# A two-layer fp32 decoder on eight cores: row-tiled self-attention scores, values in two halves, one load queue at the start, GpSimd's subtractions reordered around the norms

## The chip, the cores and the metric

The kernel runs on the 8 cores of one Trainium2 chip, one batch row for each core, with the same program and the same weights on all of them and no communication. The metric is the device time in microseconds (us) of the slowest core; lower is better. Engines are called by their short names: PE (TensorE, matrix products), DVE (VectorE), ACT (ScalarE), POOL (GpSimd), SP (SyncE, which here only issues transfers).

## The reference, cut to what matters

```python
def reference(x, ctx_768, mask, ...):                    # x (8, 100, 256), ctx (8, 361, 192), all float32
    x = x + self_attention(layernorm(x), L0)             # 16 heads of 16, no mask, no output projection
    x = x + cross_attention(layernorm(x), ctx, mask, L0) # 16 heads of 16, with output projection
    x = x + moe(layernorm(x), L0)                        # shared 512 wide, and 16 experts of 64, 4 of 16 by groups
    x = x + self_attention(layernorm(x), L1)             # causal, biases, output projection
    x = x + single_head_cross_attention(layernorm(x), ctx, L1)
    x = x + moe(layernorm(x), L1)                        # 8 experts of 704, 2 of 8
    return x
# self attention of one head h:  softmax(q_h k_h^T / 4) v_h
```

Both feed-forward blocks are computed for all experts, and the router's weights multiply the hidden values.

## The kernel before, in words

Each core keeps its 100 rows of x in the on-chip memory. The five engines each run one list of instructions in order, written out by hand, and wait for each other on semaphores. There is no planner: the order in each engine's block is the order of the work, and a waiting instruction holds up everything that stands behind it on its engine. A core goes through six sub-layers: self attention 0, cross attention 0, feed-forward 0, self attention 1, cross attention 1, feed-forward 1. Each begins with `layer_norm` (DVE lines 652 to 681; POOL computes the inverse deviation in `inverse_deviation`, L344, when it comes to it in its list; PE turns the result over at L1009, ACT and DVE copy the two halves out at L447 and L681) and ends when DVE adds to x and raises `x_done`.

The loads. SP (L281 to L336) issues x, the context `ctx`, the cross attention's weights, the mask and the first chunk of feed-forward 0's weights (1.5 MB) one after another; ACT issues the first attention's weights `wqkv0`, the identity, the head mask `hmask` and the causal mask (L433 to L436). Later SP copies the cross attention's rounded keys into a stacked layout (L305) and issues the other weight chunks (L294). Feed-forward 1 has 16 chunks of 1.1 MB, of which 8 stay in place and 8 are loaded over them as soon as the products with the old ones are done.

The weights of the feed-forward blocks are split in two parts that PE multiplies at full rate: ACT rounds a piece of a chunk (`round_weights`, L451, instructions at L457), and POOL subtracts the rounded piece from the raw one (`rests`, L361, at L371); DVE takes three pieces of feed-forward 1 inside feed-forward 0 (`DVE_STAGE2`, L249, at L687) and one of each late chunk. Where ACT has four roundings between self attention 0 and the next thing that is asked of it (L504), they wait for the landing of the whole first chunk.

Self attention (PE L1032, ACT L460, DVE L695). PE computes four projections, the keys and queries of heads 0 to 7 and of heads 8 to 15, each 128 rows (8 heads of 16) by 100. The score product of four heads is one product over all 128 rows: the queries of 8 heads against a staged copy of the keys, `kst`, in which each head's block of 100 columns keeps only the 16 rows of that head and zeros elsewhere (`stage_keys`: DVE for heads 0 to 7, POOL for 8 to 15 from a copy `k1`). So a group of four heads is one product of 128 rows by 400 columns (L1051), in layer 1 after a product that puts the causal mask in (L1050). DVE takes the maximum and subtracts (`softmax`, L711), ACT exponentiates, PE turns (L1059), ACT evacuates, PE multiplies by the values (L1066) with a column of ones for the sums, and after the fourth group DVE takes the reciprocals and multiplies (L739, L742) over all 16 heads at once. `keep_warm` (L1004) are products on zeros whose result nobody reads; they keep PE busy where it would wait.

Cross attention 1 has its query weights folded into the keys: `query_keys` (L1295) and a row `rowX` from the query bias (L1301, evacuated by ACT in `x1_query_keys`). Before, the row stands ahead of `layer_norm(3)` on PE, and the second `query_keys` after self attention 1.

## Time and profile before

| | |
|---|---|
| median of 3 runs (lowest, highest) | 157.2 us (156.1, 157.58) |
| the profiled execution, its own time | 155.69 us |
| span of its slowest core (core 6), and of all eight | 153.9 us, 151.0 to 153.9 |
| PE busy | 138.3 us (90%), 934 products |
| PE weight loads | 110.7 us (72%) |
| POOL busy | 106.1 us (69%) |
| ACT busy | 94.6 us (61%) |
| DVE busy | 85.4 us (55%) |
| DMA | 27.84 MB, mean 181 GB/s |

The profile is of one execution on the slowest of its cores, core 6; the span is from the first to the last instruction, and the run's time has 1.8 us around it (155.69 - 153.9). PE busy at 90% does not mean that PE bounds the kernel: part of it is work on zeros, part runs at a low clock, and in a pipelined engine a product counts as busy while it drains. A share of busy time is a mean over stages with different limits, so what follows goes by stages, by each engine's instructions in order of time. Lines L1 to L1426 are those of the kernel before.

### The profile page before, as it was taken

The page shows a single profiled execution, that of the slowest core. Times are in us where ns is not written, and L with a number is a line of the kernel's source. Part 1 is how long each engine was busy: PE and PEld are TensorE (multiplying, and loading weights), DVE is VectorE, ACT ScalarE, POOL GpSimd, SP SyncE. Part 2 cuts the span into 40 slices and gives each one's busy share as a digit, 9 for nine tenths or more (in the row PEclk, how much of TensorE's full clock was granted, in tenths as well). Part 3 has the DMA queues.
Part 4 walks back from the last instruction along what each step waited for, and adds up shares of the span by engine and source line. Part 5 has one row for each costly group of instructions (what it writes and reads, how often), then busy time and mean ns, then how long its engine had stood idle before and what let it go on. Part 6 is the DMA issues. An engine that isn't in the chain of part 4 may idle for free.

```text
span 153.9 us, 2714 instructions; the slowest of 8 cores (151.0 to 153.9 us)
## 1 busy us (share of the span) xinstructions
PE 138.3 (90%) x934; PEld 110.7 (72%) x938; DVE 85.4 (55%) x231; ACT 94.6 (61%) x204; POOL 106.1 (69%) x100
## 2 busy tenths in 40 slices
PE   6199999999997998989999878999999699989992
PEld 2086685856864676856685544799999599979992
DVE  0425728699864646996751625534434489735231
ACT  2112676599997598967866572453554999754230
POOL 1306126699849999809999572999087699999800
PEclk9956999999999999999999999999999999999999
DMA  4896725999951999989300000004699999800000
GB/s 97 234 269 201 299 77 139 318 260 295 313 179 32 332 328 355 353 299 403 156 4 0 0 0 0 4 0 122 227 357 305 322 312 317 298 0 0 0 4 27
DMA packets 6429, 27.84 MB, mean 181 GB/s; under 512 B 1692, under 2 KB 3024, under 8 KB 4496
## 3 DMA queue, kind: packets, MB, share of 16 engines
q1 hardware_dynamic: 5874, 26.77, 52.4%
q10 hardware_dynamic: 542, 0.90, 2.4%
q8 instruction: 8, 0.13, 0.3%
q14 instruction: 5, 0.04, 0.1%
HBM read 26.82 MB, written 0.10 MB: 175 GB/s over the span
## 4 chain that ended last, share of the span: by engine, by line
PE 59%; DMA 21%; DVE 9%; issue 4%; ACT 3%; POOL 0%; ACTq 0%; SPq 0%; DVEq 0%
DMA w_raw<-ffn_in 17%; PE ps L1227 8%; PE ps L1228 7%; PE ps L1229 7%; DMA ident<-ident_in 4%; PE ps L1051 4%; PE ps L1019 4%; PE ps L1066 3%; PE ps L1165 3%; PE ps L1059 2%; PE ps L1004 2%; PE ps L1185 2%; PE ps L1295 2%; PE ps L1009 2%; PE ps L1257 2%
## 5 line engine op out<-in xcount | busy, mean ns | idle before, releaser
L371 POOL TENSOR_TENSOR w_rest<-w_raw,w_rounded 128x512 fp32r<-128x512 f32 (+2 forms) x55 | 88.5, 1641 | 13.5 <-ACT w_rounded L457 13.3
L457 ACT ACTIVATE w_rounded<-w_raw 128x704 fp32r<-128x704 f32 (+2 forms) x64 | 44.6, 744 | 8.6 <-DMA w_raw<-ffn_in 8.6
L1227 PE MATMUL ps<-w_rounded,xh 128*100 128x352 f32 (+1 forms) x76 | 25.6, 336 | 0.0
L1228 PE MATMUL ps<-w_rest,xh 128*100 128x352 f32 (+1 forms) x76 | 25.4, 334 | 0.0
L1229 PE MATMUL ps<-w_rounded,xl 128*100 128x352 f32 (+1 forms) x76 | 25.3, 333 | 0.0
L1227 PE MATMUL ps<-w_rounded,hiddenTh 128*100 128x256 f32 x56 | 17.0, 303 | 3.1 <-DVE hiddenTl L946 3.1
L936 DVE SCALAR_TENSOR_TENSOR hidden<-sg,comb,ps 100x352 f32<-100x352 f32 x16 | 9.3, 578 | 15.0 <-PE ps L1229 9.8
L1228 PE MATMUL ps<-w_rest,hiddenTh 128*100 128x256 f32 x56 | 15.8, 281 | 0.0
L1229 PE MATMUL ps<-w_rounded,hiddenTl 128*100 128x256 f32 x56 | 15.6, 279 | 0.0
L687 DVE TENSOR_TENSOR w_rest<-w_raw,w_rounded 128x704 fp32r<-128x704 f32 (+1 forms) x11 | 14.3, 1309 | 0.0
L346 POOL TENSOR_TENSOR rstd<-veps,mhalf 100x1 f32<-100x1 f32 x6 | 3.3, 554 | 15.7 <-DVE veps L661 15.7
L946 DVE TENSOR_TENSOR hiddenTl<-ps,hiddenTh 128x300 fp32r<-128x300 f32 (+2 forms) x19 | 8.8, 462 | 9.5 <-ACT hiddenTh L562 9.2
L1229 PEld LDWEIGHTS ps<-w_rounded,xl 128*100 128x100 f32 x76 | 12.5, 164 | 0.8
L1228 PEld LDWEIGHTS ps<-w_rest,xh 128*100 128x100 f32 x76 | 12.5, 165 | 0.7
L1227 PEld LDWEIGHTS ps<-w_rounded,xh 128*100 128x100 f32 x76 | 12.5, 164 | 0.7
L553 ACT ACTIVATE sg<-ps 100x352 f32<-100x352 f32 (+1 forms) x17 | 8.0, 468 | 7.9 <-PE ps L1229 7.9
L1227 PEld LDWEIGHTS ps<-w_rounded,hiddenTh 128*100 128x100 f32 x56 | 9.2, 164 | 4.0 <-DVE hiddenTl L946 3.9
L562 ACT ACTIVATE hiddenTh<-ps 128x300 fp32r<-128x300 f32 (+2 forms) x19 | 7.8, 409 | 5.3 <-PE ps L1257 5.3
L1004 PE MATMUL ps<-idle 128*128 128x512 bf16 x29 | 9.7, 451 | 1.3 <-DVE idle L753 1.2
L527 ACT ACTIVATE pX<-pX,mx 100x361 f32<-100x361 f32 x16 | 9.5, 598 | 0.5 <-DVE mx L784 0.5
L1228 PEld LDWEIGHTS ps<-w_rest,hiddenTh 128*100 128x100 f32 x56 | 9.3, 166 | 0.0
L1229 PEld LDWEIGHTS ps<-w_rounded,hiddenTl 128*100 128x100 f32 x56 | 9.2, 165 | 0.0
(182 smaller groups left out, 260.4 us busy)
## 6 DMA issues: line engine op xcount, KB each, us to landing
w_raw<-ffn_in SPq DMA_DIRECT2D x12, 1088.0 KB, 8.0
w_raw<-ffn_in SPq DMA_DIRECT2D x3, 1536.0 KB, 9.4
w_raw<-ffn_in SPq DMA_DIRECT2D x4, 960.0 KB, 6.9
wqkv<-wqkv_in ACTq DMA_DIRECT2D x1, 768.0 KB, 6.4
wqkv<-wqkv_in SPq DMA_DIRECT2D x1, 768.0 KB
wq<-wq_in SPq DMA_DIRECT2D x1, 512.0 KB
wo<-wo_in SPq DMA_DIRECT2D x1, 512.0 KB
wkv<-wkv_in SPq DMA_DIRECT2D x1, 384.0 KB, 9.3
```

What stands on the lines that cost most here:

```text
L371: pool.tensor_tensor(rest[f][s][:, cols], raw[f][s][:, cols], rounded[f][s][:, cols].bitcast(F32), ALU.subtract).then_inc(weights[f].rest_ ...
L457: act.activation(rounded[f][s][:, cols], raw[f][s][:, cols], ACT.Copy).then_inc(weights[f].rounded, 1)
L527: act.activation(pX[:, h % RING, 0:S], pX[:, h % RING, 0:S], ACT.Exp, scale=-1.0, bias=mx[:, h:h + 1], accum_out=sm[:, h:h + 1]).then_inc( ...
L553: act.activation(gate if f == 0 and c > 0 else sg[c % len(sg)][:, 0:F.W], gate, ACT.Silu).then_inc(q.silu, 1)
L562: act.activation(hiddenTh[c % 2][:, 0:n, :], ps[:, turned_bank(f, c), 0:n * T], ACT.Copy).then_inc(q.hT, 1)
L687: dve.tensor_tensor(rest[1][s][:, cols], raw[1][s][:, cols], rounded[1][s][:, cols].bitcast(F32), ALU.subtract) \
L936: dve.scalar_tensor_tensor(h, sg[c % len(sg)][:, 0:F.W], comb[:, e:e + 1], up, ALU.mult, ALU.mult) \
L946: dve.tensor_tensor(hiddenTl[c % 2][:, 0:n, :], ps[:, turned_bank(f, c), 0:n * T].rearrange("p (b t) -> p b t", b=n), hiddenTh[c % 2][:, 0 ...
L1004: pe.matmul(ps[:, bank, :], idle[:, 0:128], idle[:], start=True, stop=True)
L1227: pe.matmul(out, lh, rh, start=start, stop=False)
L1228: pe.matmul(out, lh, rl, start=False, stop=False)
L1229: return pe.matmul(out, ll, rh, start=False, stop=stop)
```

## The change

- Scores. `kst` becomes 128 rows by 2 by 100 for each half of the heads: even heads in one block, odd heads in the other (`parity`, made by DVE from `hmask`), so that 32 rows hold one pair of heads. Each half's scores are four products of 32 rows by 200 columns, each on its own rows of the array and into its own bank (0 to 3); the first half's scores lie in columns 0 to 199 and the second half's in 200 to 399. DVE stages all keys itself with two instructions of 200 columns in place of two of 400; POOL's two of 400 and ACT's copy `k1` go.
- Order in self attention on PE: three projections, the first half's scores, the fourth projection, the values, then the second half's scores. In layer 1 the causal mask is put into the four banks ahead of `layer_norm(3)`, once.
- Values in two halves of eight heads, in two banks (7 and 2); reciprocal, product, and in layer 0 the addition to x, are done by half. In layer 1 the turning, the copy and the output projection too go by half.
- The row from the query bias (L1301) goes from ahead of `layer_norm(3)` to after self attention 1, and ACT's copy of it with it.
- Loads. `wqkv0` is issued by SP right behind x, then SP waits for x to land, and then issues the rest as before, with the causal mask ahead of the first chunk; ACT keeps the identity and `hmask`.
- POOL. `DVE_STAGE2` goes: its three pieces are POOL's. The first piece stands behind `inverse_deviation(1)` in place of ahead of it, one piece goes from ahead of `inverse_deviation(2)` to behind it, and one more stands ahead of `inverse_deviation(3)`; three instead of two stand ahead of `inverse_deviation(5)`, and eight instead of seven behind it.
- Cross attention 0: the last groups' turned reciprocal comes earlier on DVE; PE's projections of the first two groups move from heads 13 and 14 to head 14 and to after the third group's values. Banks are renumbered, and the numbers of `keep_warm` change.

```diff
         @block.sync
             sp.dma_start(x[:], x_in).then_inc(ld.x, 16)
+            sp.dma_start(wqkv0[:], wqkv0_in).then_inc(ld.w0, 16)
+            sp.wait_ge(ld.x, 16)
             sp.dma_start(ctx[:, :, 0:S], ctx_in).then_inc(ld.kv0, 16)
...
             sp.dma_start(mask[:], mask_in.partition_broadcast(T)).then_inc(ld.x0, 16)
+            sp.dma_start(causal[:], causal_in).then_inc(ld.const, 16)
         @block.gpsimd
-            stage_keys(0)
...
-            rests(0, own[0][:1])
             inverse_deviation(1)
-            rests(0, own[0][1:3])
+            rests(0, own[0][:3])
...
-            rests(0, own[0][9:11])
+            rests(0, own[0][9:10])
             inverse_deviation(2)
-            rests(0, own[0][11:])
-            rests(1, own[1][:4])
+            rests(0, own[0][10:])
+            rests(1, own[1][:5])
             inverse_deviation(3)
-            rests(1, own[1][4:6])
-            stage_keys(1)
+            rests(1, own[1][5:7])
...
-            rests(1, own[1][6:12])
+            rests(1, own[1][7:13])
...
-            rests(1, own[1][12:14])
+            rests(1, own[1][13:16])
             inverse_deviation(5)
-            rests(1, own[1][14:])
+            rests(1, own[1][16:])
         @block.scalar
-            act.dma_start(wqkv0[:], wqkv0_in).then_inc(ld.w0, 16)
             act.dma_start(ident[:], ident_in).then_inc(ld.ident, 16)
             act.dma_start(hmask[:], hmask_in).then_inc(ld.hmask, 16)
-            act.dma_start(causal[:], causal_in).then_inc(ld.const, 16)
...
             turned_x(3)
-            x1_query_keys(1)
             round_weights(1, 2)
             act.wait_ge(scaled.biases, 1)
             self_attention(1)
+            for k in range(KD):
+                act.wait_ge(att[1].aT_mm, k + 1)
+                act.activation(attnT[:, k, :], ps[:, 5, T * k:T * k + T], ACT.Copy).then_inc(att[1].aT_evac, 1)
             round_weights(1, 1)
-            act.wait_ge(att[1].aT_mm, 1)
-            act.activation(attnT[:], ps[:, 5, 0:KD * T], ACT.Copy).then_inc(att[1].aT_evac, 1)
+            x1_query_keys(1)
             round_weights(1, 3)
         @block.vector
+                def stage_keys(m):
+                    dve.wait_ge(a.qk_mm, 2 * m + 1)
+                    keys = ps[:, PROJECTED[2 * m], 0:T].unsqueeze(1).broadcast_to([128, 2, T])
+                    heads = parity[:].unsqueeze(2).broadcast_to([128, 2, T])
+                    if s == 0:
+                        dve.tensor_tensor(kst[:, m], keys, heads, ALU.mult).then_inc(a.staged, 1)
...
+                for half in range(2):
...
+                    dve.wait_ge(a.pv_mm, 2 * half + 2)
+                    dve.reciprocal(rinv[:, heads], o[:, :, HD]).then_inc(a.rec, 1)
+                    dve.wait_ge(a.rec, half + 1)
+                    dve.tensor_tensor(attended, o[:, :, 0:HD], rinv[:, heads].unsqueeze(2).broadcast_to([T, HPK, HD]), ALU.mult) \
+                        .then_inc(a.o_done, 1)
...
                     turned_rest(1)
-                    for c, j in DVE_STAGE2[:1]:
-                        weight_rest(c, j)
                     turned_rest(2)
-                    for c, j in DVE_STAGE2[1:]:
-                        weight_rest(c, j)
         @block.tensor
+                def scores(m, pair):
+                    pe.wait_ge(a.staged, m + 1)
                     pe.wait_ge(a.q_evac, m + 1)
+                    if m == 1:
+                        pe.wait_ge(a.sub, pair + 1)
+                    for i in (2 * pair, 2 * pair + 1):
+                        rows = slice(32 * i, 32 * i + 32)
+                        pe.matmul(ps[0:T, i, 2 * T * m:2 * T * m + 2 * T], qT[rows, m, :], kst[rows, m].rearrange("p two t -> p (two t)"),
+                                  start=s == 0, stop=True, skip_group_check=True).then_inc(a.s_mm, 1)
...
+                for u in range(3):
+                    projection(u)
+                scores(0, 0)
+                scores(0, 1)
+                projection(3)
...
+                scores(1, 0)
                 turn(0)
+                scores(1, 1)
...
             query_keys(0, 4)
+            layer_norm(3)
+            keep_warm(2, 5)
+            turned_x(3)
+            self_attention(1, [lambda: keep_warm(2, 7), lambda: keep_warm(2, 4), lambda: keep_warm(2, 4), lambda: keep_warm(1, 4)])
             for k in range(KD):
                 last = pe.matmul(ps[0:1, 3, 0:S], bqkx[:, 0, k:k + 1], kX[:, k, :], start=k == 0, stop=k == KD - 1)
             last.then_inc(x1.m_mm, 1)
+            query_keys(1, 0)
+            context_values(1, 4, wkvx).then_inc(x1.v_mm, 1)
```

## Rows read from the trace of the kernel before

**Rows 1.** Span and mean granted clock of two cores.
```profile
core 6: 153.9 us, clock 0.978
core 7: 151.0 us, clock 0.989
```

**Rows 2.** Core 6, ACT in order of time: start, us, operation, idle before.
```profile
21.49 2.17 ACT L457 ACTIVATE w_rounded<-w_raw 128x512 fp32r<-128x512 f32 x4
23.90 0.47 ACT L500 ACTIVATE kTh<-ps 128x362 fp32r<-128x362 f32 x1 [0.24 <-PE ps L1103]
```

**Rows 3.** Core 6, SP's issues in order of time: start, us of issuing.
```profile
4.70 0.34 SPq L294 DMA_DIRECT2D w_raw<-ffn_in  x1
```

**Rows 4.** Core 6, line 294 in the first 20 us.
```profile
DMA to landing us min/median/max: 16.5/16.5/16.5
```

**Rows 5.** Core 6, DVE in order of time, self attention 0's end and norm 1.
```profile
23.35 0.42 DVE L746 TENSOR_TENSOR x<-x,ps 100x256 f32<-100x256 f32 x1
...
25.08 0.52 DVE L692 TENSOR_TENSOR kTl<-ps,kTh 128x362 fp32r<-128x362 f32 x1
```

**Rows 6.** Core 6, PE in order of time, to the queries of cross attention 0.
```profile
7.56 0.60 PE L1009 MATMUL ps<-ident,xn 100*128 100x100 f32 x2 [3.15 <-DMA ident<-ident_in]
...
8.80 3.58 PE L1019 MATMUL ps<-xnT,wqkv 128*128 128x100 f32 x16
...
23.70 1.89 PE L1029 MATMUL ps<-wkv,ctx 96*128 96x256 f32 x8
...
26.93 2.00 PE L1019 MATMUL ps<-xnT,wq 128*128 128x100 f32 x16
```

**Rows 7.** Core 7, PE, DVE and SP in order of time, one line of each.
```profile
7.56 2.00 PE L1019 MATMUL ps<-xnT,wqkv 128*128 128x100 f32 x16
...
19.60 0.42 DVE L746 TENSOR_TENSOR x<-x,ps 100x256 f32<-100x256 f32 x1
...
4.34 0.52 SPq L294 DMA_DIRECT2D w_raw<-ffn_in  x1
```

**Rows 8.** Core 7, line 294 in the first 20 us.
```profile
DMA to landing us min/median/max: 13.2/13.2/13.2
```

**Rows 9.** Core 6 by stretches: busy PE PEld DVE ACT POOL, PE clock, DMA, GB/s.
```profile
8.00:10.00 2.00, 2.00 (x9) 1.58 (x8) 0.26 (x1) 0.25 (x1) 0.00 (x0) 0.50 0.88 240
```

**Rows 10.** Core 6, PE in order of time, the last two groups' values.
```profile
44.18 1.52 PE L1185 MATMUL ps<-pXT,vS 128*32 128x100 f32 x48
```

**Rows 11.** Core 6, ACT, DVE and PE in order of time, feed-forward 0.
```profile
58.35 0.79 ACT L457 ACTIVATE w_rounded<-w_raw 128x704 fp32r<-128x704 f32 x1 [0.82 <-DMA w_raw<-ffn_in]
...
63.35 2.23 DVE L687 TENSOR_TENSOR w_rest<-w_raw,w_rounded 128x704 fp32r<-128x704 f32 x1
...
66.13 0.36 PE L1227 MATMUL ps<-w_rounded,hiddenTh 128*100 128x256 f32 x1 [0.98 <-DVE hiddenTl L946]
```

**Rows 12.** Core 6, PE, ACT and DVE in order of time, self attention 1.
```profile
71.14 1.11 PE L1019 MATMUL ps<-xnT,wqkv 128*128 128x100 f32 x8
...
73.18 0.84 PE L1051 MATMUL ps<-kst,qT 128*100 128x400 f32 x2
...
73.42 1.98 ACT L457 ACTIVATE w_rounded<-w_raw 128x704 fp32r<-128x704 f32 x3
...
82.09 0.26 DVE L739 RECIPROCAL rinv<-ps 100x16 f32<-100x16 f32 x1 [3.08 <-PE ps L1066]
...
84.90 0.42 DVE L750 TENSOR_TENSOR x<-x,ps 100x256 f32<-100x256 f32 x1 [2.09 <-PE ps L1318]
```

**Rows 13.** Core 6, PE in order of time, the bias row and cross attention 1's scores.
```profile
68.91 1.38 PE L1301 MATMUL ps<-kX,bqkx 128*1 128x361 f32 x4
...
88.46 1.43 PE L1331 MATMUL ps<-mX,xnT 128*100 128x361 f32 x4 [0.45 <-DVE xnT L681]
```

**Rows 14.** Core 6, POOL in order of time, feed-forward 1.
```profile
95.81 12.06 POOL L371 TENSOR_TENSOR w_rest<-w_raw,w_rounded 128x768 fp32r<-128x768 f32 x7
111.71 2.10 POOL L371 TENSOR_TENSOR w_rest<-w_raw,w_rounded 128x704 fp32r<-128x704 f32 x1 [3.84 <-ACT w_rounded L457]
```

More of the change, by code:

```diff
@@ L718, in softmax @@
                         .then_inc(a.sub, 1)
                 if s == 0:
-                    dve.wait_ge(ld.hmask, 16)
-                for g in range(GROUPS // 2):
-                    stage_keys(g)
+                    dve.wait_ge(scaled.parity, 1)
+                for m in range(KD):
+                    stage_keys(m)
                 softmax(0)
@@ L1065, in values @@
                         h = HG * g + j
-                        last = pe.matmul(ps[0:T, 7, h * (HD + 1):(h + 1) * (HD + 1)], pT[:, h, :], V[:, h, :], start=True, stop=True)
+                        i = h % HPK
+                        last = pe.matmul(ps[0:T, ATTENDED[h // HPK], i * (HD + 1):(i + 1) * (HD + 1)], pT[:, h, :], V[:, h, :],
+                                         start=True, stop=True)
                     last.then_inc(a.pv_mm, 1)
-                if s == 1:
-                    pe.wait_ge(pool_made.causal, 2)
-                scores(0)
-                scores(1)
+                for u in range(3):
[3 more added lines that the diff above has]
+                projection(3)
                 for k in range(KD):
@@ L1289, in _ @@
             pe.wait_ge(ld.l1, 16 * L1_LOADS)
+            pe.wait_ge(pool_made.causal, 2)
+            for bank in range(BANKS):
+                pe.matmul(ps[0:T, bank, 0:HG * T], identR[:], causalR[:].rearrange("p h t -> p (h t)"), start=True, stop=True)
             def query_keys(m, bank):
```

157 lines of the change are left out of this document (68 added, 89 removed).

## The prediction, on record before the changed kernel ran

> **What bounds the kernel now.** I read the spans of the cores first: all eight end within 3 us, core 6 last [rows 1], so core 6 is the one to follow. The chain of waits for core 6 is mostly PE, so a gain must come from places where PE waits, runs slowly, or does what can go. I then went through each engine in order of time, stage by stage. Three things are to be seen.
>
> First, the start. PE waits 3.15 us for the identity, works at half clock [rows 6, 8] (granted clock 0.50, the 1.2 GHz level), and needs 3.58 us for 16 projection products which take 2.00 at the full clock, both on core 7 [rows 7] and later on core 6 [rows 6]. x is complete at 23.35 + 0.42 = 23.8 us [rows 5]. On core 7, at full clock, the same stage takes 19.60 - 7.56 = 12.0 us from first projection to the addition [rows 7]; on core 6 it takes 23.35 - 8.80 = 14.6.
>
> Second, a hidden limit close behind it. The first 1.5 MB weight chunk is issued at 4.70 [rows 3] and lands 16.5 us later [rows 4], at 21.2. ACT's four roundings, which need the whole chunk, start at 21.49 [rows 2], just behind. ACT's list puts them ahead of the rounding of the second half of the keys, and DVE's rest of these keys stands ahead of the second norm's result. So whatever self attention 0 gains, the second norm can't come out sooner than the chunk allows. On core 7 the chunk lands at 4.34 + 13.2 = 17.5 [rows 7, 9].
>
> Third, feed-forward 0: DVE spends 2.23 us on a weight rest between two things PE needs, and PE idles 0.98 us [rows 11]. Feed-forward 1 is a third of the time; PE is busy nearly throughout, and the change does not touch its products.
>
> **The change part by part**, for core 6; minus is a gain.
>
> *Start and self attention 0.* Before the roundings everything gets faster: the identity leads ACT's queue, x has no 0.77 MB beside it, the projections start sooner (core 6's wait of 3.15 us bounds that gain), and 12.0 us at full clock in place of 14.6. x would be ready by about 19 or sooner. Now the chunk decides. From its landing: roundings 2.17, keys 0.47 [rows 2], then what now runs from DVE's rest of the keys to the queries' projections, 26.93 - 25.08 = 1.85 [rows 5, 6]; sum 4.5, plus 0.1 to start. With the chunk at 21.2 the projections start at 25.8 in place of 26.93: **-1.1**. When does it land? SP now waits for x and issues the chunk behind the causal mask. The wait holds up all of SP's issues behind it (context, keys' and values' weights, queries' and output weights, mask, causal mask, chunk), at most until x is there. The bytes ahead of the chunk are the same, and core 6 was moving 240 GB/s with all it had at 8 to 10 us [rows 8], so I keep 21.2. Bounds: 17.5 as on core 7, a gain of 1.1 + 3.7 = 4.8; later by as much as the issue is put off, x's landing and two more issues, 2.6 us by my estimate from the issue at 4.70 [rows 3], a loss of 1.5. The Trainium skill, DMA: Bandwidth & Descriptors, "Issuing engines are not separate DMA queues", says that loads from SP and ACT run on the same 16 engines and that spreading them saves only issue time. By that rule the one queue moves the landing neither way, and the sum stays.
>
> The waiting has a price of its own. PE's last filler there, the context's values, ends at 23.70 + 1.89 = 25.6 [rows 6], 1.8 us after x. If that work ends by 21, and the turning of the norm, some 1.2 us ahead of projections (8.80 - 7.56) [rows 6], can't start before 24.6, PE idles 3.6 us or more. A wait of 3.15 us [rows 6] was followed by the 0.50 clock [rows 8]. So the queries' 16 products then take up to 3.58 in place of 2.00. Bounds 0 and 1.6; I take **+1.3**, near the upper, because the idle is longer than the one that the rows show.
>
> *Cross attention 0.* The second group's projection now stands between the third and fourth groups' values, where PE runs 48 products in 1.52 us without a pause [rows 10]; its slot at head 13 stays empty. Two more products of 256 columns there, **+0.3** (bounds 0 and 0.4). The turned reciprocal has cover either way: 0.
>
> *Feed-forward 0.* The three rests leave DVE: PE's 0.98 idle goes, **-1.0**. The other waits stay: ACT waits 0.82 for the chunk from memory at 58.35 [rows 11], which was issued on x's completion, so one piece fewer ahead of POOL's `inverse_deviation(2)` gives nothing on this core. POOL gets three more pieces of 12.06/7 = 1.7 us [rows 14], 5.2 us, and loses its two staging instructions. After the fifth norm it has eight pieces, 13.8 us from 95.8, done at 109.6, and only at 111.71 does it get its next one after 3.84 us of idle [rows 14]. So the cover is that idle; gone, each piece would cost 1.7. Bounds 0 and +1.7, taken 0.
>
> *Self attention 1.* Scores: two products of four heads took 2 x 0.84 busy, or 1.3 us for a half [rows 12]; four row tiles take between a quarter and all of this. Neither end decides. The fourth projection now stands behind the first scores, so ACT's second query copy comes at 2.7 us after the start, then three roundings of 1.98 together [rows 12] ahead of the first exponential, at 4.8; it was at 73.42 + 1.98 - 71.14 = 4.2 [rows 12]. So the exponentials start 0.5 later, and from there PE's turnings, values and seven idle products (three before) fill PE's time; the fourth group's values end some 0.6 later than now. What is gained lies in the tail: from 82.09 to 84.90 it is 2.8 [rows 12], and with the first half turned and projected beside the fourth group's values about 1.9, by my estimate. Sum **-0.3** (bounds -1.0, if the idle products only fill waits, and +0.6). A rule speaks against the tiles. First the row: 24 column-tiled products of 100 columns take 1.52/2 = 0.76 us [rows 10], while untiled ones take 2.00/16 = 0.125 each [rows 6], 3.0 for 24; four at a time is 0.75, so 0.01 is left for going in and out of tiling. The Trainium skill, TensorEngine Tiling (Array Packing), "Key Properties", says that a change of tiling mode drains the engine; by the row that drain is at most 0.1, by the rule some more for each of four changes, which the bound of +0.6 holds.
>
> *Around norms 3 and 4.* The causal mask's four products go to where PE waits for norm 3; the bias row, 1.38 busy and 1.3 us from start to start [rows 13], leaves that place and lands behind self attention 1. There PE already has all the work it can hide: it reaches cross attention 1's scores 88.46 - 84.90 = 3.56 us after the addition [rows 12, 13], with the row ahead of it 4.8. ACT's three roundings come between the row's copy and the last keys' copy, ending at about the same time. **+1.3** (bounds +0.3 and +1.4), and -0.1 before norm 3.
>
> Sum: -1.1 + 1.3 + 0.3 - 1.0 - 0.3 + 1.3 - 0.1 = **+0.4 us**. The profiled execution took 155.69 us in all, so 156.1; the median of the runs shown stands 1.5 above it, so 157.2 + 0.4 = **157.6 us**.
>
> **The rivals.**
> (a) The clock holds while PE waits for the chunk: without the 1.3 the sum is -0.9, 156.3 us. For it, core 7 had the full clock at its first projections after a shorter wait [rows 7]; against it, rows 6 and 8. Chance 0.15.
> (b) The chunk lands early on every core, as on core 7 [rows 7, 9], because the first loads no longer compete: -4.8, no clock loss; the other terms give +0.2, in all -4.6, or 152.6; halfway, with the chunk at 19, 154.1. For it, cores with the same bytes differ by 3.7 us; against it, nothing in the change takes bytes away. Chance 0.25, worth 153.4, the mean of the two.
> (c) Slower: SP's wait for x puts off the chunk's landing by the whole 2.6 us. Then the second norm comes 1.5 later than now, and the clock term stays: 157.6 + 2.6 = 160.2. It decides from a landing after 22.3 on the slowest core. For it, the chunk is the last in the queue; against it, the engines had work queued all along. Chance 0.15.
> (d) The change doesn't do what it says: row tiles run one after another. As argued the scores' time decides nowhere, so 157.6 to 158.2. Chance 0.05. The forecast itself has 0.40.
>
> **How the numbers follow.** Most likely 157.6 us, its own range 156.0 to 159.2 by the bounds of the terms. The range goes into (b) and (c): 153.4 to 160.0. A measurement of this kernel tells 1% (1.6 us) from no change. Faster by over 1%: (b) and the low ends of (a) and the forecast, 0.25 + 0.10 = 0.35. Slower by over 1%: (c) and the high end of the forecast, 0.15 + 0.05 = 0.20. Within: 0.45.
>
> **What would show it.** In the profile after, on a slow core: ACT waits at its first rounding for the chunk, and self attention 0's addition is done well before; PE has idle time ahead of norm 1's turning and a granted clock near 0.5 behind it. The 0.98 before feed-forward 0's last products is gone. In self attention 1 the first exponential follows three roundings; the tail from reciprocal to addition is under 2 us. Cross attention 1's scores start about 4.8 us after the addition. POOL still waits for ACT before its first late piece. Wrong would be: no wait for the chunk, or a wait of POOL's that PE feels.

## The result, and the profile of the changed kernel

The changed kernel takes 166.3 us (median of 4 runs, 164.7 to 168.2), the kernel before 156.7 in the same comparison: a ratio of 1.063, 95% interval 1.042 to 1.083. The forecast was 157.6 with a range of 153.4 to 160.0: it expected a change too small to see, and the kernel is 6% slower. Medians here and below are of all executions, while ratios leave out slow ones, in which one half of the chip runs longer at a lower clock or the time stands well above the fastest; since the long clock falls of these kernels can put an execution among those, a ratio can lie below what the median says.

The profiled execution took 165.4 us. Its eight cores no longer end together. The view of the cores gives span and mean granted clock of each:

```profile
core 2: 149.7 us, clock 1.000
core 3: 163.3 us, clock 0.937
core 5: 147.6 us, clock 1.000
core 6: 153.7 us, clock 0.978
core 7: 160.5 us, clock 0.935
```

Core 6, on which the prediction was built [rows 1], is 0.2 us faster than before, and core 5 is 4.5 us faster than its 152.1. But the time is that of the slowest core, and that is now one whose TensorE clock fell for long. Before, core 6 at 153.9 us ended last, at a mean clock of 0.978 like others that fell briefly.

VectorE's first instruction of each norm cuts the span into stages. By its start on each core, in us, lowest and highest of the eight:

| stage | before | changed |
|---|---|---|
| norm 0 starts at | 4.6 to 5.5 | 3.2 to 4.3 |
| norm 0 to 1 (self attention 0) | 15.4 to 18.7 | 15.0 to 20.3 |
| norm 1 to 2 (cross attention 0) | 23.5 to 24.1 | 24.5 to 32.1 |
| norm 2 to 3 (feed-forward 0) | 20.8 to 21.5 | 17.9 to 19.3 |
| norm 3 to 4 (self attention 1) | 17.1 to 18.3 | 18.0 to 23.9 |
| norm 4 to 5 (cross attention 1) | 9.0 | 10.5 to 11.7 |
| norm 5 to the last addition | 55.0 to 57.0 | 54.6 to 56.0 |

Three stages have a long upper end; the two that set the slowest core come first. **Self attention 1** takes 18.0 us on cores 2, 5 and 6 and 22.7 to 23.9 on the other five. Two-microsecond stretches of core 3 (length, then busy us of PE, of its weight loads PEld, of DVE, ACT and POOL, then granted clock, DMA share and GB/s) show why:

```profile
76.00:78.00 2.00, 2.00 (x14) 1.28 (x12) 1.93 (x4) 1.20 (x3) 2.00 (x3) 1.00 0.95 404
78.00:80.00 2.00, 0.64 (x8) 0.37 (x6) 1.58 (x4) 1.88 (x4) 2.00 (x2) 1.00 0.16 65
80.00:82.00 2.00, 2.00 (x10) 1.00 (x10) 1.00 (x2) 0.93 (x2) 2.00 (x2) 0.52 0.00 0
86.00:88.00 2.00, 2.00 (x12) 1.50 (x11) 0.50 (x2) 0.00 (x1) 0.37 (x1) 0.50 0.00 0
92.00:94.00 2.00, 2.00 (x7) 0.85 (x6) 0.00 (x0) 0.93 (x2) 0.00 (x0) 0.56 0.00 0
```

From 80 to 93 us the granted clock is 0.50 (the 1.2 GHz level), though PE is busy throughout. Before, three cores had a fall of 2 to 4 us as this stage began, and none a longer one. PE on core 3 in order of time, at the point where it falls:

```profile
77.56 0.58 PE L1043 MATMUL ps<-kst,qT 32*100 32x200 f32 x4
79.50 0.55 PE L1051 MATMUL ps<-ident,P 100*100 100x100 f32 x4 [1.36 <-ACT P L464]
...
82.33 1.40 PE L1059 MATMUL ps<-V,pT 100*100 100x17 f32 x8
```

and on core 5, whose clock held:

```profile
68.88 0.58 PE L1043 MATMUL ps<-kst,qT 32*100 32x200 f32 x4
70.81 0.55 PE L1051 MATMUL ps<-ident,P 100*100 100x100 f32 x4 [1.35 <-ACT P L464]
...
72.60 0.80 PE L1059 MATMUL ps<-V,pT 100*100 100x17 f32 x8
```

Order and wait are the same. PE does the row-tiled score products (the profile counts each of these products twice, so x4 are two), then waits 1.36 us for the first exponential, which ScalarE gives only after three roundings. The same roundings stood there before, but there PE still had the mask's and the score products of three groups to do and came to its first turning without a wait (72.94 to 76.42 us on core 6). One core loses the clock and the other doesn't; where it is lost, eight value products take 1.40 us instead of 0.80. So two causes were possible, the wait or the tiles, and each could be tested.

**Cross attention 0** takes 24.5 us on four cores, 26.3 to 32.1 on the others. On core 3, ScalarE in order of time has the wait that answers to [rows 2]:

```profile
24.45 2.19 ACT L449 ACTIVATE w_rounded<-w_raw 128x512 fp32r<-128x512 f32 x4 [7.03 <-DMA w_raw<-ffn_in]
```

The chunk is issued there at 7.8 us, against 4.13 on the same core before, and lands 16.7 us later (the view holds this issue and the next one; the longer landing is this one's):

```profile
L300 SPq DMA_DIRECT2D w_raw<-ffn_in x2: 498/537/576, 7.8 to 18.9; - x2
...
DMA to landing us min/median/max: 11.0/13.8/16.7
```

PE waits 6.46 us for norm 1, and what follows runs at half clock (first a PE line in order of time, then a stretch of core 3):

```profile
27.88 0.69 PE L1002 MATMUL ps<-ident,xn 100*128 100x100 f32 x2 [6.46 <-DVE xn L658]
29.26 3.39 PE L1012 MATMUL ps<-xnT,wq 128*128 128x100 f32 x16
```

```profile
28.00:30.00 2.00, 2.00 (x8) 1.69 (x9) 0.34 (x2) 0.77 (x2) 0.88 (x1) 0.50 0.43 106
```

Cores 4 and 7 have the same wait, of 4.50 and 2.49 us, and the same fall. Core 6 has neither: its 26.3 us hold 1.81 us of idle PE ahead of the output projection for which the profile shows nothing waited for.

**The start** gains less than the earlier norm 0 promises. The attention's weights, now behind x in one queue, are waited for on every core, 0.34 to 2.85 us, longest on core 1:

```profile
9.44 2.86 PE L1012 MATMUL ps<-xnT,wqkv 128*128 128x100 f32 x12 [2.85 <-DMA wqkv<-wqkv_in]
```

The first projections start at 7.4 to 9.4 us, against 7.6 to 8.9 before. This is the third long end: cores 1 and 6, whose clock fell there for about 7 us, need 20.3 and 19.1 us from norm 0 to norm 1.

Core 3 against itself before, last addition 160.5 instead of 148.1: start -0.4, self attention 0 -2.0, cross attention 0 +8.6, feed-forward 0 -1.7, self attention 1 +6.8, cross attention 1 +1.5, feed-forward 1 -0.5; in all +12.3.

**Feed-forward 0** gained more than forecast. On core 5 before, VectorE in order of time (the core 6 row of [rows 11] is one of its kind):

```profile
59.95 3.19 DVE L687 TENSOR_TENSOR w_rest<-w_raw,w_rounded 128x704 fp32r<-128x704 f32 x1
63.07 0.56 DVE L946 TENSOR_TENSOR hiddenTl<-ps,hiddenTh 128x400 fp32r<-128x400 f32 x1
63.55 1.74 DVE L687 TENSOR_TENSOR w_rest<-w_raw,w_rounded 128x704 fp32r<-128x704 f32 x2
```

and GpSimd beside it:

```profile
57.79 4.60 POOL L371 TENSOR_TENSOR w_rest<-w_raw,w_rounded 128x704 fp32r<-128x704 f32 x3
```

A rest of 704 columns takes 3.19 us, or 0.87 for each of the next two, and the rests of the turned hidden values stand between. The slow one ends at 63.14, 0.75 us after GpSimd's three rests (57.79 + 4.60 = 62.39), so it looks like one instruction that waited for them. With VectorE's rests gone, cores 0, 2, 5 and 6 do the stage in 17.9 us.

### The profile page after: what moved, and what is told of

The parts are those of the page before. It is cut to its first block, busy times and chain, and to the rows that moved or that the text cites. A ratio compares the mean times of both kernels' runs of the same rounds, so it can differ in the third digit from the quotient of the medians.

```text
span 163.3 us, 2760 instructions; the slowest of 8 cores (147.6 to 163.3 us)
## 1 busy us (share of the span) xinstructions
PE 144.3 (88%) x958; PEld 115.0 (70%) x958; DVE 82.8 (51%) x234; ACT 93.9 (58%) x203; POOL 108.1 (66%) x99
## 4 chain that ended last, share of the span: by engine, by line
PE 55%; DMA 23%; ACT 8%; DVE 6%; issue 3%; SPq 2%; POOL 1%; DVEq 0%; ACTq 0%
DMA w_raw<-ffn_in 21%; PE ps L1241 9%; PE ps L1242 9%; PE ps L1243 9%; PE ps L997 3%; ACT w_rounded L449 3%; PE ps L1012 3%; PE ps L1059 3%; ACT pX L513 2%; PE ps L1271 2%; DMA x<-x_in 2%; PE ps L1051 2%; PE ps L1206 1%; PE ps L1002 1%; PE ps L1198 1%
## 5 line engine op out<-in xcount | busy, mean ns | idle before, releaser
L368 POOL TENSOR_TENSOR w_rest<-w_raw,w_rounded 128x704 fp32r<-128x704 f32 (+2 forms) x58 | 93.5, 1646 | 11.9 <-ACT w_rounded L449 11.8
L997 PE MATMUL ps<-idle 128*128 128x512 bf16 x37 | 14.2, 503 | 1.2 <-DVE idle L745 1.2
L352 POOL TENSOR_TENSOR rstd<-veps,mhalf 100x1 f32<-100x1 f32 x6 | 3.3, 555 | 17.1 <-DVE veps L648 17.0
L1002 PE MATMUL ps<-ident,xn 100*128 100x100 f32 x12 | 3.2, 319 | 8.7 <-DVE xn L658 8.7
L1002 PEld LDWEIGHTS ps<-ident,xn 100*128 100x128 f32 x12 | 1.7, 147 | 12.3 <-DVE xn L658 9.8
L674 DVE TENSOR_TENSOR w_rest<-w_raw,w_rounded 128x704 fp32r<-128x704 f32 x8 | 10.1, 1262 | 0.0
```

The source lines that it names most:

```text
L368: pool.tensor_tensor(rest[f][s][:, cols], raw[f][s][:, cols], rounded[f][s][:, cols].bitcast(F32), ALU.subtract).then_inc(weights[f].rest_ ...
L674: dve.tensor_tensor(rest[1][s][:, cols], raw[1][s][:, cols], rounded[1][s][:, cols].bitcast(F32), ALU.subtract) \
L997: pe.matmul(ps[:, bank, :], idle[:, 0:128], idle[:], start=True, stop=True)
```

## The experiments

Two theories at first. **W**: TensorE does too little because it waits (for the exponential, behind the roundings). **R**: the row-tiled products are themselves what the clock does not see. In the score products of 128 rows, of 64 rows and on the same 32 rows below, the sums run over other heads than they should; only the times of these kernels are of use. Beside each median I give, over all timed executions, on how many cores the mean clock of the whole span was under 0.95; a short fall gives 0.97 to 0.99, so this counts long ones.

| kernel | median us (runs) | ratio to before, 95% interval | cores under 0.95 |
|---|---|---|---|
| before | 156.7 (19) | 1 | 0 of 152 |
| changed | 166.3 (4) | 1.063 (1.042 to 1.083) | 18 of 32 |
| filler at the wait | 162.6 (4) | 1.035 (1.021 to 1.049) | 6 of 32 |
| roundings behind the exponentials | 162.4 (10) | 1.013 (1.005 to 1.021) | 10 of 80 |
| scores on 128 rows | 157.7 (10) | 1.005 (0.998 to 1.012) | 0 of 80 |
| scores on 64 rows | 163.7 (5) | 1.054 (1.044 to 1.064) | 6 of 40 |
| four tiles on the same 32 rows | 174.6 (6) | 1.122 (1.110 to 1.134) | 36 of 48 |
| fillers in both self attentions | 158.4 (4) | none given | 0 of 32 |
| bias row back | 168.3 (6) | none given | 30 of 48 |

Where median and ratio part, as with the roundings, I rest on the counts.

The kernels were run in several sets, each beside the kernel before and each ratio taken within its set; the sets are on different chips. The changed kernel itself stands in the first set only, but two kernels with its score products lost the clock in two others: the bias row with 30 of 48, and the rest ahead of norm 1 (below) with 13 of 16. In the set of the same 32 rows and of the fillers in both self attentions the kernel before was not free of it: 6 of its 88 core executions were under 0.95, all in two of eleven executions (163.0 and 164.9 us). The fillers in both self attentions and the last two kernels below, all of that set, had 0 of 128 together.

**Filler products at the wait.**

```diff
                 scores(1, 0)
+                if s == 1:
+                    keep_warm(4, 7)
                 turn(0)
```

> The changed kernel with four 512-column filler products (0.30 us each at the full clock) put in self attention 1 into the 1.36 us in which TensorE waits for ScalarE's first exponential. Theory W (the clock falls because TensorE does little around that wait): the granted clock stays 1.00 through self attention 1 on all cores, norm 3 to norm 4 takes 18.0 to 18.5 us everywhere instead of 22.7 to 23.9 on five cores, and the kernel takes about 161.5 us (changed kernel 166.3). Rival R (the row-tiled products are what the clock does not see, with or without fillers): the clock still falls on several cores, 165 to 167. Rival C (chance of a core, nothing to do with this stretch): the fall stays as frequent, 165 to 167.

Measured: 162.6 us. In self attention 1 the clock held on all eight cores, and norm 3 to norm 4 took 17.5 to 18.1 us. That is theory W for this stage. But cores 1 and 5 now stand out with a fall in self attention 0, norm 0 to norm 1 25.0 and 24.5 us, and core 7 waits 5.41 us for the chunk in cross attention 0 (30.6 us, with a fall). PE on core 1 is never idle over 2 us there and still stays at half clock from 8 to 33 us. So filling this wait cures one stage; it doesn't say what in the row-tiled stages brings the fall.

**The first exponential ahead of the roundings.**

```diff
-                if s == 1:
-                    round_weights(1, 3)
                 exp(0)
 ...
                 evac(3)
+                if s == 1:
+                    round_weights(1, 3)
```

> The changed kernel with ScalarE's three weight roundings of self attention 1 moved from ahead of its four exponentials to behind its last PSUM eviction, so that TensorE's wait of 1.36 us for the first exponential goes. Theory W: the clock stays 1.00 in self attention 1, norm 3 to norm 4 is about 17 us (18.0 less the wait, plus up to 0.5 of new wait elsewhere), GpSimd's rests come later without being on the path; about 160.5 us. Rival R: the clock falls as before, and only the 1.4 us of wait goes: 165. Rival P: the roundings, now late, hold up the attention's last steps or feed-forward 1: 161 to 164 with a clock that holds.

Measured: 162.4 us, more than W's 160.5, but the three runs of ten without a long fall took 157.7, 158.0 and 160.0. The wait went: PE on core 3, in order of time, goes from scores to transposes without a gap:

```profile
75.37 0.58 PE L1043 MATMUL ps<-kst,qT 32*100 32x200 f32 x4
75.88 0.55 PE L1051 MATMUL ps<-ident,P 100*100 100x100 f32 x4
```

Norm 3 to norm 4 is 17.2 to 17.8 us on six cores and 18.7 and 18.8 on two whose clock fell for about 3.4 us. Core 1 again has the long fall in self attention 0 (26.6 us from norm 0 to norm 1), and on cores 0, 3, 4 and 7 ScalarE waits 2.7 to 5.0 us for the chunk (28.1 to 30.0 us from norm 1 to norm 2). Both edits repair self attention 1, neither the start.

**The scores on all 128 rows.**

```diff
-                        rows = slice(32 * i, 32 * i + 32)
+                        rows = slice(0, 128)
```

> The changed kernel with each of the score products of both self attentions done on all 128 rows instead of its 32 (same count, same columns; the products then sum over all heads, so the computation is changed). Theory W: the products are not what decides, the clock falls in self attention 1 on about as many cores as in the changed kernel (five of eight in its profile), the rest grows by 0 to 0.6 us a self attention since pairs no longer overlap: 166 to 168. Rival R (row tiles keep too little of the array busy): the clock holds on all cores, norm 3 to norm 4 18.0 to 18.6, 161.5 to 163 us.

Measured: 157.7 us, lower than even R asked, and no core execution of 80 under 0.95. Five cores of the profile have a fall at the start, of 6.8 us at most (core 4, where PE had waited 3.94 us for the attention's weights and norm 0 to norm 1 took 22.6); in self attention 1 none has one. The roundings, the order and the loads are those of the changed kernel. This one part of the change, the rows of a product, carries 8.6 of the 9.6 us by the medians. But with 128 rows PE is also busy longer: all score products together, grouped by line and shape (count, busy us, mean ns), in the profile of 128 rows

```profile
L1043 PE MATMUL ps<-kst,qT 128*100 128x200 f32 x32 | 7.8, 386 | 0.1
```

and in the changed kernel, where pairs overlap,

```profile
L1043 PE MATMUL ps<-kst,qT 32*100 32x200 f32 x32 | 4.3, 387 | 0.1
```

So a rival T came up: the time at work counts, and the tiles merely shorten it.

**64 rows.**

```diff
+                        rows = slice(64 * pair, 64 * pair + 64)
```

> The changed kernel with its score products on 64 rows each (two of them on one half of the rows, so that they follow each other and the two halves overlap less; the products then sum over four heads, so the computation is changed). Theory A (what the clock needs is rows at work, and more of them help): fewer cores lose the clock for 10 us or more than in the changed kernel (18 of 32 core executions have a mean clock under 0.95 there, none of 80 with 128 rows), 158 to 163 us. Rival B (any row tile is as bad as another): 165 to 167, over a third of the cores under 0.95.

Measured: 163.7 us (161.1 to 169.7), 6 of 40 cores: between 32 and 128 rows, as theory A expected, though the time is 0.7 over the range that it gave. In its profile self attention 1 takes 24.9 and 24.0 us on cores 3 and 4 and 18.2 to 18.7 on the rest.

**Four tiles on the same 32 rows.**

```diff
+                        rows = slice(0, 32)
```

> The changed kernel with all four score products of a pair of calls done on the same 32 rows (rows 0 to 31 of queries and keys for each), so that no two overlap: as many product columns, one after the other, as in the run with 128 rows, but a quarter of the array's rows (the heads are then the wrong ones, so the computation is changed). Theory A (rows at work are what the clock needs): TensorE is busy with the score products for about 7.8 us in all as with 128 rows (4.3 in the changed kernel), and yet cores fall below a mean clock of 0.95, a fifth of them or more; 163 to 168 us. Rival T (what counts is the time in which TensorE works; row tiles only shorten it by overlapping): the clock holds as with 128 rows, no core under 0.95, 157.5 to 159.

Measured: 174.6 us, 36 of 48 cores. It is the run that decides. At the full clock, on core 3, PE in order of time, the first four score products (x8) and, later, the wait for the first exponential are

```profile
68.83 1.56 PE L1043 MATMUL ps<-kst,qT 32*100 32x200 f32 x8
...
73.75 0.55 PE L1051 MATMUL ps<-ident,P 100*100 100x100 f32 x4 [1.03 <-ACT P L464]
```

and in the kernel with 128 rows, on core 2,

```profile
66.42 1.57 PE L1043 MATMUL ps<-kst,qT 128*100 128x200 f32 x8
...
71.15 0.55 PE L1051 MATMUL ps<-ident,P 100*100 100x100 f32 x4 [1.20 <-ACT P L464]
```

The products take the same time, and the wait is the shorter one in the kernel that loses the clock (1.02 us on cores 0 and 4, just before they lose it). The one kernel has a mean clock under 0.95 on three cores of four and the other on none; in self attention 1 of the profiles the clock falls on six cores of eight and on none. Rival T is out. What is far off is the size: I expected 163 to 168. Of eight cores of its profile five stay low from about 9 to 36 us, norm 0 to norm 1 28.4 to 29.4 us. Core 0 by stretches:

```profile
8.00:10.00 2.00, 1.59 (x11) 1.62 (x11) 0.53 (x2) 0.20 (x1) 0.00 (x0) 0.78 0.98 260
20.00:22.00 2.00, 2.00 (x7) 1.07 (x6) 1.15 (x2) 0.00 (x0) 0.00 (x0) 0.50 0.00 0
36.00:38.00 2.00, 1.97 (x13) 1.42 (x11) 0.26 (x1) 1.05 (x3) 0.96 (x1) 0.89 0.61 152
```

while core 0 with 128 rows, after a fall of its own at the start, is back within 5 us (PE, length, and the rest as above):

```profile
10.00:12.00 2.00, 2.00 (x14) 1.91 (x13) 0.78 (x3) 0.25 (x1) 0.00 (x0) 0.69 0.99 250
12.00:14.00 2.00, 2.00 (x8) 1.78 (x7) 1.15 (x2) 0.00 (x0) 0.00 (x0) 0.50 0.82 304
14.00:16.00 2.00, 2.00 (x13) 1.76 (x12) 1.57 (x3) 1.22 (x3) 0.00 (x0) 0.96 0.74 222
```

The longest fall of that profile is the 6.8 us named above, after a longer wait for the weights (3.94 us) than any core has here (2.60). So the narrow products do two things: they let the clock fall after a short wait, and they keep it down once it is low.

**Fillers in both self attentions, tiles kept.**

```diff
                 scores(0, 1)
+                if s == 0:
+                    keep_warm(2, 7)
                 projection(3)
 ...
                 scores(1, 0)
+                keep_warm(4 if s == 1 else 2, 7)
                 turn(0)
```

> The changed kernel, row tiles kept, with fillers in both self attentions: four before the first transposes of self attention 1 (as in the first filler run, 162.6 us), and in self attention 0 two behind the first four score products and two ahead of the first transposes. If the row tiles' lost work is what lets the clock fall, fillers give it back in self attention 0 too: falls at the start end after 4 to 8 us instead of up to 25, no core has a mean clock under 0.95, norm 0 to norm 1 16 to 21 us, and the time is 158 to 160. Rival (the long falls at the start come from late weights alone): some cores keep norm 0 to norm 1 at 24 to 26 us, 162 to 164.

Measured: 158.4 us, no core under 0.95, norm 0 to norm 1 16.6 to 21.0 us, no fall in self attention 1. The lost work can be given back as work that computes nothing. The two slowest cores of the profile, 2 and 6, are now those where ScalarE waits 3.85 and 4.49 us for the chunk (29.3 and 29.6 us from norm 1 to norm 2).

**The loads as before, on top of 128 rows.** ScalarE issues the attention weights and the causal mask again, and SyncE doesn't wait for x.

```diff
             sp.dma_start(x[:], x_in).then_inc(ld.x, 16)
-            sp.dma_start(wqkv0[:], wqkv0_in).then_inc(ld.w0, 16)
-            sp.wait_ge(ld.x, 16)
 ...
-            sp.dma_start(causal[:], causal_in).then_inc(ld.const, 16)
```

> The changed kernel with score products on all 128 rows (the computation is changed by that, as in the run of that name), and with the loads as before: attention weights and causal mask on ScalarE's queue, the context not waiting for x. Against the run with full rows alone (157.7). Theory L (the new order of the loads makes the first feed-forward chunk land late and lets norm 0 finish ahead of the weights): norm 0 starts at 4.6 to 5.5 us instead of 3.0 to 3.6, no core waits 2 us or more for the chunk, norm 1 to norm 2 stays 24.5 everywhere, and norm 1 starts no later than now (20 to 22 in the middle of the cores), 156.0 to 157.7. Rival E (the earlier x is worth its 1.4 us): every later point moves back by 1.0 to 1.5 us, 158.5 to 159.5.

Measured: 157.7 us (7 runs), the same as with the new loads. Norm 0 starts at 4.2 to 6.0 us. ScalarE waits at most 1.34 us for the chunk, where the changed kernel waits 2.5, 4.5 and 7.0 on cores 7, 4 and 3, and norm 1 to norm 2 is 24.5 to 24.7 us on all eight. That is theory L, but against its true partner, 128 rows with the new loads, only one core differs: core 5 waited 2.85 us there and took 26.3, the other seven 24.5. The landings of the first chunk say more. In the profiles of the five kernels with the old loads the latest is at 21.2 us; in the nine with the new ones the latest of each is at 21.6 to 22.5, and at 24.4 in the changed kernel. So the new loads put off the latest landing by about 1 us as a rule and by 3 at worst, and this is felt only on a core that is through self attention 0 early. The earlier x is worth nothing in the end, since PE then waits for the weights behind it.

**The rest ahead of norm 1.**

```diff
+            rests(0, own[0][:1])
             inverse_deviation(1)
-            rests(0, own[0][:3])
+            rests(0, own[0][1:3])
```

> The changed kernel with GpSimd's first rest put back ahead of norm 1's deviation, the other two behind it. Theory S (GpSimd, with a rest more behind the norm, comes to its first query staging 0.53 us late, just when VectorE stages its own, and the two exclude each other: 1.61 us for VectorE's two instead of 1.07): the pair takes 1.07 us again on the cores whose chunk lands in time, and norm 1 to norm 2 is 24.0 there instead of 24.5; the time itself stays within the scatter of 164 to 168. Rival: the extra 0.54 comes from something else, 1.61 and 24.5 stay.

Measured: norm 1 to norm 2 is 23.99 us on cores 0, 1 and 7 and 24.02 on core 5 (24.5 before the edit). In the changed kernel, core 2, GpSimd's rests keep it until its first staging, just when VectorE stages (GpSimd, then VectorE, in order of time):

```profile
23.17 2.50 POOL L368 TENSOR_TENSOR w_rest<-w_raw,w_rounded 128x512 fp32r<-128x512 f32 x2
25.61 0.86 POOL L391 TENSOR_TENSOR qmh<-qTh,hmask 128x400 fp32r<-128x400 f32 x1
...
25.37 1.61 DVE L770 TENSOR_TENSOR qml<-qTl,hmask 128x200 fp32r<-128x200 f32 x2
```

and with the edit, core 1:

```profile
27.33 0.85 POOL L392 TENSOR_TENSOR qmh<-qTh,hmask 128x400 fp32r<-128x400 f32 x1 [0.66 <-ACT qTh L508]
...
27.62 1.06 DVE L771 TENSOR_TENSOR qml<-qTl,hmask 128x200 fp32r<-128x200 f32 x2
```

VectorE's second staging takes 0.35 us in both. Its first takes 1.34 us or 0.79: it ends at 26.71 or 28.41, each time 0.24 us after the end of GpSimd's staging (25.61 + 0.86 = 26.47; 27.33 + 0.85 = 28.18). So GpSimd is in its way in both kernels, and the pair takes 1.61 or 1.06 us by how late GpSimd's staging comes. The two exclude each other, and half of the stage's growth from 23.5 to 24.5 is that. The Trainium skill, SBUF — State Buffer, "SBUF: two separate sides", says that VectorE with two SBUF inputs and GpSimd contend for one port pair and that whoever starts first blocks the other for its whole instruction; the two ends right behind GpSimd's agree, as does that of the 3.19 us rest above. The time of this kernel, 168.5 in two runs with 13 of 16 cores under 0.95, says nothing on half a microsecond.

**The bias row back ahead of norm 3.** Its product goes into bank 7 before the norm, ScalarE evicts it there, and the two places behind self attention 1 go.

```diff
             query_keys(0, 4)
+            for k in range(KD):
+                last = pe.matmul(ps[0:1, 7, 0:S], bqkx[:, 0, k:k + 1], kX[:, k, :], start=k == 0, stop=k == KD - 1)
+            last.then_inc(x1.m_mm, 1)
+            pe.wait_ge(x1.m_evac, 2)
             layer_norm(3)
```

> The changed kernel with the bias row (two products of one output row and ScalarE's eviction of it) moved back ahead of norm 3, into a PSUM bank that is free there. By the step of the prediction that costs the move 1.3 us: norm 4 to norm 5 falls from 10.5 us (cores whose clock held) to about 9.2, norm 2 to norm 3 and norm 3 to norm 4 grow by at most 0.3 together, the time falls by about 1.2 us to 165, if the same cores lose their clock in self attention 1. Rival: the row was hidden and the growth of norm 4 to norm 5 has another cause: 10.5 stays, 166.3. The clock in self attention 1 is expected to fall as in the changed kernel by every theory.

Measured: norm 4 to norm 5 falls from 10.5 to 9.0 us, more than the 1.3 of the step; but norm 3 to norm 4 rises from 18.0 to 18.8 where the clock holds, so only some 0.75 of the 1.5 is left. The time, 168.3, is a miss for both theories: more cores lost the clock than in the changed kernel (30 of 48). I didn't settle whether the edit or the scatter between sets of runs is behind that.

**One part alone: the rests given to GpSimd, in the kernel before.**

```diff
-        DVE_STAGE2 = [(2, 0), (2, 1), (2, 2)]
+        DVE_STAGE2 = []
 ...
-            rests(1, own[1][6:12])
+            rests(1, own[1][6:13])
...
```

The later slices move with it, so that three pieces in place of two stand ahead of `inverse_deviation(5)`.

> The kernel before with one part of the change alone: VectorE's three weight rests in feed-forward 0 given to GpSimd, which takes the last of them in self attention 1 and later. Theory D (VectorE's rest there is slow because GpSimd works beside it: 3.19 us for one of 704 columns against 0.87 for each of the next two, and the last two turned rests of hidden stand behind them): norm 2 to norm 3 falls from 21.1 to about 18.2 us on all cores, the clock falls around 64 to 68 us go, and the kernel takes 153.5 to 154.5 us (before 156.7). By the step of the prediction the gain there is 1.0: 155.7. Rival Q (GpSimd's queue, 13 us of rests longer around norm 3, holds up the norm's deviation and its key staging in self attention 1): the gain is given back, 156 to 158.

Measured: 155.5 us (10 runs), ratio 0.994, interval 0.988 to 0.999. Norm 2 to norm 3 is 18.9 to 19.0 us, 2 less than before: more than the 1.0 of my step, less than the 2.9 of theory D. Part of it is lost again, as the rival had it but later: norm 4 to norm 5 is 9.8 instead of 9.0, because GpSimd still had a rest to do when the norm called. VectorE on core 0:

```profile
83.50 0.61 DVE L671 TENSOR_SCALAR xn<-ps,rstd 100x128 f32<-100x128 f32 x2 [1.10 <-POOL rstd L346]
```

**The same with one rest fewer ahead of norm 4** (6 pieces as before).

```diff
-            rests(1, own[1][6:13])
+            rests(1, own[1][6:12])
...
```

Three pieces still stand ahead of `inverse_deviation(5)`; the piece goes behind it.

> The kernel before with VectorE's three rests of feed-forward 0 given to GpSimd, and none of them taken ahead of norm 4 (in the earlier run of this part alone GpSimd came 1.10 us late to norm 4's deviation and norm 4 started 0.8 us later than it could). Expected by the theory of GpSimd's queue: norm 2 to norm 3 19.0 as there, norm 4 to norm 5 9.0 instead of 9.8, 0.7 us below that run (155.5): 154.9, ratio to the kernel before 0.989. Rival: the rests pushed behind norm 5 stall feed-forward 1 (norm 5 to the end over 57 us): 156 to 157.

Measured: 154.3 us (6 runs), ratio 0.985, interval 0.978 to 0.991; norm 4 to norm 5 is back at 9.02 us on all cores, feed-forward 1 55.3 to 56.7. This kernel is 1.5% faster than the kernel before, and so well ahead of the changed one.

**And 13 fillers instead of 8 at the start.**

```diff
-            keep_warm(8, 0)
+            keep_warm(13, 0)
```

> The previous kernel (the kernel before, the rests on GpSimd) with 13 filler products instead of 8 at the start, which cover the 2.9 us in which TensorE waits for norm 0. Theory W: the clock falls of 4 to 8 us at the start go on most cores (they are on 5 of 8 cores of that part's profile), norm 0 to norm 1 falls from 17.0 to 18.0 to 15.4 to 16.5 on them, and the slowest core gains 1 us: 153.9. Rival: x arrives so that the fillers run past norm 0 and cost up to 0.7 us, and the fall comes later in the self attention: 155 to 156.

Measured: 154.3 us, ratio 0.982, interval 0.975 to 0.989: not to be told from the one before. Norm 0 to norm 1 is 16.1 to 17.3 us on six cores, where it was 16.8 to 18.7 on all eight, but two still fall at the start, and three, not one, have a short fall around 50 us. A miss by 0.4 us.

## Why the prediction was wrong

**Self attention 1, "-0.3 (bounds -1.0 and +0.6)", is the step that failed.** I priced the row-tiled products by their own duration alone, found that "neither end decides", and left it. Their price lay in the clock that TensorE is granted: on five cores the stage grew by 4.4 to 6.8 us, each against itself. The 128-row and the same-tile runs show it: products of equal duration, 0 of 80 against 36 of 48 cores. I had priced a clock fall, but only for a wait at the start [rows 6, 9], and never asked in which other stages the change gives PE a wait and less work around it. Where the clock held, the sum came out within its bounds: on core 6 from the first projection to the addition 84.50 - 70.31 = 14.2 us, against 84.90 - 71.14 = 13.8 before [rows 12], so +0.4 in place of -0.3. The tail was right (2.0 us, forecast 1.9); the first exponential came 5.2 us after the first projection, forecast 4.8. No rival had this mechanism. Rival (d), tiles in series, asked about their time again: they did overlap, 0.58 us for the second half's first two products against 0.84 on 128 rows.

**Self attention 0 has the same error, hidden.** The start term took a short fall as the worst. With narrow products the fall can stay: norm 0 to norm 1 took 24.5 to 26.6 us on three cores in the kernels whose self attention 1 was cured. The profile of the changed kernel itself doesn't show it: its falls there last about 7 us, no longer than with 128 rows.

**The start's other steps.** "The projections start sooner" fails: the weights behind x are waited for instead of the identity, and while core 6 gains 0.8 us there (8.80 to 7.97), cores 1 and 7 lose 0.9 and 1.2. The mechanism after that, that ScalarE waits for the chunk, PE for norm 1, and the clock falls there, is in the trace, but on cores 3, 4 and 7 and not on core 6, whose chunk landed at 18.0, 2.7 us before ScalarE asked for it. The landing was mis-sized: I kept 21.2 and gave rival (c) 23.8; on core 3 it is 7.75 + 16.7 = 24.45, where it was 18.3 before: the issue slid by 3.6 us, and the landing took 2.5 longer. That rival came true on part of the cores. What it costs alone, its 160.2 or less, no run isolates; the kernel with fillers in both self attentions has such waits and takes 158.4. The term's 1.3 for the clock is 1.4 there (16 products in 3.39 us instead of 2.00), with more behind it.

**Cross attention 0, +0.3:** it was +1.0, at the full clock. 0.5 is GpSimd's rest behind the norm, which I had not priced at all; the other half, where the projections stand between the value groups, was not tried by itself.

**Feed-forward 0, -1.0:** it was -3.0 on core 6. I took only PE's last idle of 0.98 [rows 11] and not that the slow rests also delay the turned rests before it. The rests alone give 2.0; what gives the other 1.0 no run isolates.

**The bias row, +1.3:** +1.46 on core 6. Right in size; undone, 0.75 of it is net.

**Norm 3, -0.1, and GpSimd's more pieces at 0:** from norm 3 to the first projection core 6 takes 3.35 us in place of 2.88, so +0.5. VectorE now waits 0.61 us for the deviation of norm 3 on core 5:

```profile
63.69 0.61 DVE L658 TENSOR_SCALAR xn<-ps,rstd 100x128 f32<-100x128 f32 x2 [0.61 <-POOL rstd L352]
```

I had looked for the cost of GpSimd's three more pieces after the fifth norm only [rows 14].

**The choice of the core.** For core 6 the forecast was +0.4, and it came to -0.2, by errors that cancel: start -1.7, then by stages +0.6, +2.8, -3.0, +0.9, +1.5 and -1.2. The slowest of eight is another matter: 18 of 32 core executions had a long fall, every one of the four runs has at least four cores with it, and the run pays the full price. In the prediction's text, core 6's clock of 0.50 is in rows 9 and core 7's landing in rows 8.

## What to carry to other kernels

Before narrowing TensorE's products, look up the stages in which it also waits, and ask whether the granted clock will hold there; a product that is shorter or uses fewer rows may cost more by the clock than it saves (here 4.4 us and more, against some 1.4 us less of score products: 1.57 - 0.71 in the first half, twice 0.84 - 0.58 in the second). Where the metric is the slowest of several cores, price an event by the chance that any core has it. Ahead of a norm, count what GpSimd still has in its queue; a rest of 1.7 us ahead of it cost 0.8 us on all cores.

## What the runs showed of the hardware

The clock that TensorE was granted depended here not only on how long it was busy but on how many of its rows worked: score products one after another on the same 32 rows, busy for 1.56 us where products on 128 took 1.57, left 36 of 48 core executions under a mean clock of 0.95 against 0 of 80, those on 64 rows 6 of 40. The Trainium skill, TensorE: Matmul & The Clock Gate, "What's actually happening", says that the clock is set by how busy the engine has been lately. Busy time as such does not tell these runs apart, and the measurement decides. Whether rows or array cells in use count was not separated; all these products had 100 output rows. Row tiles side by side (18 of 32) did better than the same tiles one after another (36 of 48), though they kept PE busy for less time.

With filler products of 512 columns on 128 rows, which compute nothing, around the row-tiled work no core execution of 32 was under 0.95; short falls at the start and behind the wait for the chunk remained. And VectorE's and GpSimd's instructions with two SBUF inputs exclude each other: VectorE's staging of 0.35 us took 1.34 or 0.79 and ended 0.24 us after GpSimd's.
